# A vision tower's first gate from whole fp32 activations, its statistics read from PSUM, and 8 warming products in place of 29

### What is the reference?

```python
h = tok(x)                       # 1x1 conv, BN, relu -> 9 weights a pixel; 3x3 sum of the image by them
h = concatenate([cls_tok, h])    # (4, 4097, 64)
h = h + attn(layernorm(h))       # two linear state space scans (forward, backward), each through gelu
xf = layernorm(h).reshape(-1, 64)
H = gelu(xf @ W1 + b1)                          # 64 -> 256
probs = softmax(H @ Wg + bg)                    # 8 experts
assign = argmax(probs)
out = sum over e of where(assign == e, probs[:, e] * (H @ Wd[e] + bd[e]), 0)
return h + out.reshape(h.shape)
```

### What was edited?

- The first item's gate is computed straight in token layout: sixteen fp32 products with 128 x 128 blocks of the whole activations as weights and the 8 columns of Wg as moving data (`judge_whole`). Its `judge`, `keep_logits` and `turn_logits` go.
- ScalarE computes the first item's Gelus once, whole. The rounded part is a copy: two on VectorE (`part`, par 0), two on ScalarE (`round_whole`).
- The statistics of all items read PSUM, and `rest` waits for them. The Newton step of items 1 and 2 moves from VectorE to GpSimd.
- 8 warming products instead of 29. `turn_in(2)`, `hide(1, 0)` and `hide(1, 1)` go into the tile stream or later in it, and `judge(1)`, `turn_logits(1)` and the second gate's steps move one to two tiles later. The order of the three product banks changes.
- In `front` the last item's squares are one instruction, and VectorE sums them.

```diff
...
@@ -361,6 +361,8 @@
             vec.tensor_tensor(g.WgP[:, :, EX:2 * EX], g.Wg, g.WgP[:, :, 0:EX], ALU.subtract)
 
             k = CHUNKS % 2
+            v.wait_ge(squared, CHUNKS + 1)
+            vec.tensor_reduce(var[k][:], sq[:], AX.X, ALU.add).then_inc(summed, 1)
             v.wait_ge(newton, 5 * CHUNKS + 2)
             tt(corr[k][:], guess[k][:], guess[k][:], ALU.mult)
             stt(corr[k][:], corr[k][:], -0.5, var[k][:], ALU.mult, ALU.mult)
@@ -539,6 +541,9 @@
                     act.wait_ge(squared, p)
                 if p >= 2:
                     act.wait_ge(factored, p - 1)
+                if p == CHUNKS:
+                    nc.scalar.activation(sq[:].rearrange("p t f -> p (t f)"), pR[:], ACT.Square).then_inc(squared, 1)
+                    return
                 for t in range(2 * blocks(p)):
                     last = nc.scalar.activation(sq[0:rows(p), t, :], pR[0:rows(p), F * t:F * t + F], ACT.Square,
                                                 accum_out=var[p % 2][0:rows(p), t:t + 1])
...
@@ -845,7 +853,7 @@
 
     pH = lambda i, h: bank[4:6] if (i, h) == (0, 1) else bank[h:h + 1] if i == ITEMS - 1 else bank[0:2]
     pG = lambda i: bank[4:6] if i == 0 else bank[0:2]
-    pE = bank[4:7]
+    pE = (bank[6], bank[4], bank[5])
     pIdle = bank[6]
     pL = bank[7][:, 0:TILES * 2 * EX].rearrange("p (t v e) -> p t v e", t=TILES, v=2)
     pT = bank[7][0:TILES * EX, TILES * 2 * EX:TILES * 2 * EX + 128]
...
@@ -945,6 +954,14 @@
 
 
     LAST_PAIR = (1, TILES // 2 - 1)
+
+    def newton_done(i):
+
+        return 2 + 6 * i
+
+    def nth_part(i, h, par):
+
+        return 4 * i + (2 * par + h if i == 0 else pars(i) * h + par) + 1
 
     def item_quads(i):
         return slice(ITEM_Q * (1 - i), ITEM_Q * (2 - i))
@@ -1033,9 +1050,9 @@
                 pe.wait_ge(u_made, i + 1)
 
             if i == 1:
-                pe.wait_ge(activated, 2 + 4 * h)
+                pe.wait_ge(activated, nth_part(h, 0, 1))
             if i == 2:
-                pe.wait_ge(logits_kept, 2)
+                pe.wait_ge(logits_kept, 1)
             for value, weight in PARTS:
                 for par in range(pars(i)):
                     r = slice(F * par, F * par + F)
@@ -1045,10 +1062,20 @@
                     if (value, weight) == PARTS[-1]:
                         last.then_inc(hidden, 1)
 
+        def judge_whole():
+
+            for par in range(2):
+                for h in range(2):
+                    pe.wait_ge(activated, nth_part(0, h, par))
+                    for b in range(BLOCKS):
+                        last = nc.tensor.matmul(pL[:, 2 * b + par, 0, :], whole[:, h, par, 128 * b:128 * b + 128], g.Wg[:, h, :],
+                                                start=(par + h + b == 0), stop=(par + h + b == BLOCKS + 1), skip_group_check=True)
+            last.then_inc(judged, 1)
+
         def judge(i):
 
             for par in range(pars(i)):
-                pe.wait_ge(parted, 4 * i + pars(i) + par + 1)
+                pe.wait_ge(parted, nth_part(i, 1, par))
                 for value in range(2):
                     n = 2 * EX if value == 0 else EX
                     for h in range(2):
@@ -1057,10 +1084,9 @@
                 last.then_inc(weighed, 1)
 
         def turn_logits(i):
-            pe.wait_ge(logits_kept, i + 1)
-            if i >= 1:
-                pe.wait_ge(dv, GATE * (i - 1) + 2)
-                pe.wait_ge(gate_kept, i)
+            pe.wait_ge(logits_kept, i)
+            pe.wait_ge(dv, GATE * (i - 1) + 2)
+            pe.wait_ge(gate_kept, i)
             P = rows(i)
             for t in range(groups(i)):
                 last = nc.tensor.transpose(pL[0:P, t].rearrange("p v e -> p (v e)"), logits[:, t % 2, 128 * (t // 2):128 * (t // 2) + P],
@@ -1085,8 +1111,8 @@
             n = tile(i, t)
             if n >= NE:
                 pe.wait_ge(chosen, n - NE + 1)
-            else:
-                pe.wait_ge(logits_kept, 1)
+            if i == 0:
+                pe.wait_ge(parted, nth_part(0, 1, t % 2))
             P = rows(i)
             k = 0
             for h in range(2):
@@ -1112,19 +1138,19 @@
         leave(3, item_quads(1))
         leave_end()
         turn_in(1)
-        keep_warm(12)
         turn_out(0)
-        keep_warm(7)
+        keep_warm(5)
         hide(0, 0)
         hide(0, 1)
-        turn_in(2)
+        keep_warm(3)
+        judge_whole()
         turn_out(1)
-        keep_warm(10)
-        judge(0)
-        hide(1, 0)
-        turn_logits(0)
         for i, t in TILE_ORDER:
+            if i == 0 and t == 1:
+                turn_in(2)
             if i == 0 and t == 2:
+                hide(1, 0)
+            if i == 0 and t == 4:
                 hide(1, 1)
             speak(i, t)
             if i == 0 and t == 2:
@@ -1133,11 +1159,11 @@
                 add_bias(0)
             if i == 0 and t == 4:
                 turn_out(2)
-            if i == 0 and t == 5:
+            if i == 0 and t == 6:
                 judge(1)
-            if i == 0 and t == 6:
+            if i == 0 and t == 7:
                 turn_logits(1)
-            if i == 0 and t == 7:
+            if i == 1 and t == 0:
                 for h in range(2):
                     hide(2, h)
             if i == 1 and t == 1:
@@ -1162,7 +1188,7 @@
                 nc.scalar.activation(y[d][r][:, q], pY[2 * d + r][:, q], ACT.Gelu).then_inc(gelued, 1)
 
         def rest(i):
-            act.wait_ge(turned_in, i + 1)
+            act.wait_ge(counted, i + 1)
             nc.scalar.copy(hs[i][0:rows(i), 0:groups(i), :].rearrange("p t f -> p (t f)"),
                            pTurn[i][0:rows(i), 0:F * groups(i)]).then_inc(rested, 1)
 
@@ -1171,22 +1197,33 @@
             p, c = slice(0, F * pars(i)), slice(0, cols(i))
             nc.scalar.copy(u[i][0][p, c], pTurn[i][p, c]).then_inc(u_high, 1)
 
+        def activate_whole(h, par):
+
+            act.wait_ge(hidden, 2 * h + par + 1)
+            nc.scalar.activation(whole[:, h, par, :], pH(0, h)[par][:], ACT.Gelu, bias=g.b1[:, h:h + 1]).then_inc(activated, 1)
+
+        def round_whole(h, par):
+
+            act.wait_ge(activated, nth_part(0, h, par))
+            nc.scalar.copy(hid[0][0][:, h, par, :], whole[:, h, par, :]).then_inc(rounded, 1)
+
         def activate(i, h, some=(0, 1)):
 
             for par in some[0:pars(i)]:
-                n = 4 * i + pars(i) * h + par
-                act.wait_ge(hidden, n + 1)
+                n = nth_part(i, h, par)
+                act.wait_ge(hidden, n)
                 nc.scalar.activation(hid[i][0][:, h, par, :], pH(i, h)[par][:, 0:cols(i)], ACT.Gelu, bias=g.b1[:, h:h + 1])
-                if i >= 1:
-                    act.wait_ge(parted, 4 * (i - 1) + 2 * h + par + 1)
+                if i == 1:
+                    act.wait_ge(judged, 1)
+                act.wait_ge(parted, nth_part(i - 1, h, par))
                 nc.scalar.activation(whole[:, h, par, 0:cols(i)], pH(i, h)[par][:, 0:cols(i)], ACT.Gelu,
                                      bias=g.b1[:, h:h + 1]).then_inc(activated, 1)
 
         def keep_logits(i):
-            if i >= 1:
+            if i == 2:
                 act.wait_ge(judged, i)
             for par in range(pars(i)):
-                act.wait_ge(weighed, 2 * i + par + 1)
+                act.wait_ge(weighed, 2 * (i - 1) + par + 1)
                 last = nc.scalar.copy(logits[:, par, 0:cols(i)], pG(i)[par][0:2 * EX, 0:cols(i)])
             last.then_inc(logits_kept, 1)
 
@@ -1219,16 +1256,17 @@
         nc.scalar.activation(end_y[:, 1:2], pEnd[0:F, 0:1], ACT.Gelu).then_inc(gelued, 1)
         rest(1)
         high_u(0)
-        activate(0, 0)
-        activate(0, 1)
+        for par in range(2):
+            for h in range(2):
+                activate_whole(h, par)
+        for h in range(2):
+            round_whole(h, 1)
         high_u(1)
-        keep_logits(0)
-        activate(1, 0, (0,))
         tanh(0)
-        activate(1, 0, (1,))
         rest(2)
+        activate(1, 0)
+        keep_gate(0)
         activate(1, 1)
-        keep_gate(0)
         high_u(2)
         keep_logits(1)
         tanh(1)
@@ -1277,9 +1315,9 @@
 
         def statistics(i):
             P = rows(i)
-            v.wait_ge(rested, i + 1)
+            v.wait_ge(turned_in, i + 1)
             for t in range(groups(i)):
-                last = vec.bn_stats(stats[i][0:P, t, :], hs[i][0:P, t, :])
+                last = vec.bn_stats(stats[i][0:P, t, :], pTurn[i][0:P, F * t:F * t + F])
             last.then_inc(counted, 1)
             v.wait_ge(counted, i + 1)
             for t in range(groups(i)):
@@ -1289,15 +1327,18 @@
         def scale(i):
             P, T = rows(i), groups(i)
             x, guessed, c = (t[i][0:P, 0:T] for t in (var, guess, corr))
-
-            v.wait_ge(newton, 2 * i + 2)
-            vec.tensor_tensor(c, guessed, guessed, ALU.mult).then_inc(factored, 1)
-            v.wait_ge(factored, 3 * i + 1)
```

(76 more changed lines are left out.)

### Where does the old version spend its time?

How to read it: one execution, slowest core, us unless ns; L and a number is a source line. 1 busy time by engine, 2 the same in 40 slices (tenths; PEclk the granted TensorE clock), 3 DMA queues, 4 the chain that set the end, 5 groups by cost and what they waited for, 6 DMA issues and landing times.

```text
span 134.6 us, 1955 instructions; the slowest of 8 cores (133.4 to 134.6 us)
## 1 busy us (share of the span) xinstructions
PE 118.5 (88%) x636; PEld 85.5 (64%) x636; DVE 93.1 (69%) x248; ACT 59.1 (44%) x161; POOL 62.8 (47%) x115
## 2 busy tenths in 40 slices
PE   0258999999998997999999999997999999999850
PEld 0105887987976996568646978772665658746430
DVE  3876597787568627033999656557399978969983
ACT  3368856488593494410462441189655032000000
POOL 2748899979969768500000041600014261471470
PEclk9999999999999999999999999999999999999999
DMA  4995000000000000000000000000000001010101
GB/s 88 183 292 190 0 2 2 5 0 0 2 0 0 5 0 0 0 0 5 0 0 0 0 0 0 2 5 0 0 0 0 0 0 39 5 39 0 39 0 39
DMA packets 1531, 3.17 MB, mean 24 GB/s; under 512 B 178, under 2 KB 946, under 8 KB 1522
## 3 DMA queue, kind: packets, MB, share of 16 engines
q1 hardware_dynamic: 1522, 3.06, 8.2%
HBM read 2.53 MB, written 0.52 MB: 23 GB/s over the span
## 4 chain that ended last, share of the span: by engine, by line
PE 75%; ACT 8%; DVE 7%; DMA 3%; issue 2%; POOL 2%; SPq 0%; DVEq 0%; POOLq 0%
PE bank L1094 16%; PE bank L398 10%; PE bank L389 6%; PE bank L783 5%; PE bank L991 5%; DMA a_img<-in_image 3%; PE bank L380 3%; PE bank L1102 3%; PE bank L791 3%; PE bank L976 3%; PE bank L408 3%; PE bank L1042 3%; PE bank L1055 2%; PE bank L1019 2%; ACT b_hid L1179 2%
## 5 line engine op out<-in xcount | busy, mean ns | idle before, releaser
L324 DVE TENSOR_TENSOR a_prod<-bank,a_img 128x504 f32<-128x504 f32 (+1 forms) x36 | 23.6, 681 | 8.1 <-PE bank L389 8.0
L1094 PE MATMUL bank<-WdP,b_hid 128*128 128x512 f32 (+1 forms) x102 | 26.7, 406 | 0.0
L398 PE MATMUL bank<-consts,a_prod 128*128 128x128 f32 x144 | 21.9, 277 | 0.7 <-DVE a_prod L324 0.5
L398 PEld LDWEIGHTS bank<-consts,a_prod 128*128 128x128 f32 x144 | 18.2, 144 | 4.8 <-issue 2.3
L1094 PEld LDWEIGHTS bank<-WdP,b_hid 128*128 128x128 f32 (+1 forms) x102 | 17.6, 182 | 5.7 <-issue 1.1
L389 PE MATMUL bank<-a_ysb,a_conv 98*128 98x512 f32 x36 | 19.4, 549 | 2.0 <-DVE a_ysb L315 2.0
L1454 POOL TENSOR_SCALAR b_var<-b_mv 128x8 f32<-128x8 f32 (+1 forms) x3 | 1.0, 342 | 38.7 <-DVE b_mv L1286 38.7
L1365 DVE TENSOR_TENSOR b_ms<-bank,b_gate 128x512 f32<-128x512 f32 (+1 forms) x17 | 11.6, 682 | 1.9 <-PE bank L1094 1.4
L380 PE MATMUL bank<-a_img,small 128*96 128x512 f32 x8 | 5.9, 835 | 5.9 <-DMA a_img<-in_image 5.9
L962 POOL TENSOR_TENSOR b_quarter<-b_half 128x256 f32<-128x256 f32 (+1 forms) x8 | 5.9, 740 | 10.6 <-DVE b_half L1376 10.4
L389 PEld LDWEIGHTS bank<-a_ysb,a_conv 98*128 98x128 f32 x36 | 7.4, 209 | 4.0 <-issue 3.1
(11 more groups left out here) (218 smaller groups left out, 231.4 us busy)
## 6 DMA issues: line engine op xcount, KB each, us to landing
a_img<-in_image SPq DMA_DIRECT2D x1, 768.0 KB, 8.1
ffn<-in_ffn SPq DMA_DIRECT2D x1, 648.0 KB, 9.3
tokens<-b_res SPq DMA_DIRECT2D x4, 128.0 KB
a_img<-in_image SPq DMA_DIRECT2D x1, 320.0 KB, 4.6
a_ssm<-in_ssm SPq DMA_DIRECT2D x1, 320.0 KB, 8.4
consts<-in_consts SPq DMA_DIRECT2D x1, 196.0 KB, 4.9
bias<-in_bias SPq DMA_DIRECT2D x1, 128.0 KB, 9.7
small<-in_small SPq DMA_DIRECT2D x1, 90.5 KB, 2.6
```

The lines of the kernel that those rows point to most:

```text
L324: vec.tensor_tensor(prod[:, k, :, lo:hi], pW[k % NW][:].rearrange("p (r w) -> p r w", w=HW)[:, :, lo:hi], there[:, :, lo + dw:hi + dw], AL ...
L398: last = nc.tensor.matmul(pS[:, 128 * j:128 * j + 128], prod[:, k, 2 * j:2 * j + 2, :], g.ident, is_transpose=True, start=(k == 0 and j == ...
L1094: last = nc.tensor.matmul(pE[n % NE][0:P], hid[i][value][:, h, t % 2, 128 * (t // 2):128 * (t // 2) + P], WdP[weight][:, h, :], start=(k = ...
```

### How fast was the old version?

| | |
|---|---|
| Time, median of 3 runs | 136.69 us (136.63 to 136.95) |
| Profiled execution's own time | 136.74 us |
| Its span on the slowest core | 134.6 us (the 8 cores: 133.4 to 134.6) |
| TensorE (PE) products, busy | 118.5 us, 88% of the span |
| VectorE (DVE) | 93.1 us, 69% |
| GpSimd (POOL) | 62.8 us, 47% |
| ScalarE (ACT) | 59.1 us, 44% |
| Chain that ended last | TensorE 75%, ScalarE 8%, VectorE 7% |
| Tile products (L1094) | 102 products, 26.7 us |
| Warming products (L1102) | 29 products, 7.4 us |

### Faster or slower?

The kernel needs nearly the same time, 0.45% more.

The changed kernel took 137.68 us (median of 5, 137.48 to 137.92), the kernel before 136.95 us beside it (median of 5, 136.63 to 137.07). The ratio is 1.0045 with a 95% interval of 1.0023 to 1.0067: slower by about half a per cent, where 134.4 us was forecast. Ratios here leave out executions that lie more than 1.5% above the fastest of the same kernel.

What follows compares the result with a forecast made beforehand. TensorE was taken to bound the kernel from about 82 us; tiles starting near 92.8 instead of 96.18 us, less 0.9 us of moved hidden products, left 2.5 us, less 0.1 to 0.3 for waits: 134.4 us, range 133.4 to 135.9.

Steps and rivals of the forecast that it cites:

- the tile products begin 3.4 us sooner: Start of the tile stream: the tile products were to begin near 92.8 us instead of 96.18.
- hidden products moved into the tile stream: Second item's first hidden products, 0.9 us, move into the tile stream, which leaves a gain of 2.5 us.
- new waits: At the second item's gate: 0.1 to 0.3 us taken off the gain for waits that the change adds.
- The rounded copy: First item, after its turn to feature layout: the copy starts near 84.2 us instead of 85.63, 1.4 us gained.
- that TensorE sets the time: From about 82 us to the last product TensorE bounds the kernel, busy for 17.0 of 18.0 us in one stretch.
- The price of the gate products: First item's new gate: sixteen fp32 products with 32 weight loads of 128 columns take about 4 us.
- That the clock stays at 1.00: TensorE's granted clock was 1.00 in every stretch read and was taken to hold through gate and tiles.
- its strongest danger: As the tiles begin, the clock falls to 1.2 GHz, giving 138.7 us; chance of slower 0.08.
- an early stretch of short products: Early in the kernel: short products there kept clock 1.00, held as evidence against a clock fall.
- The size of the fall: At the first tiles: four tiles at 2.6 us instead of 1.5 cost 4.4 us if the clock falls.
- The squares' new form in the front part: Front: the removed tail of single squares and sums on ScalarE lies beside TensorE work and is given nothing.

### Why was the prediction wrong?

**The main cause.** The forecast was 134.4 us; the kernel took 137.68. The new gate's sixteen products, 32 passes in the trace, move only 8 columns each. They keep TensorE busy without a gap, yet the granted clock falls to 0.50 (1.2 GHz) before they end, on six of the eight cores of the profiled execution, for 3.4 or 6.8 us, just as the tile products begin. In each of the five executions five to seven cores had a mean clock under 0.985, where the kernel before had none under 0.989 in its profiled execution. The fall costs 3.1 us on the slowest core. With as many fp32 passes over 128 columns in place of 8 the kernel took 134.64 us and no core fell; with products of 512 columns in their place, 134.83 us. Both leave out the first item's gate.

**The sum without the fall: right in total, by two misses that cancel.** The forecast had the tile products begin 3.4 us sooner, gave back 0.9 us for hidden products moved into the tile stream and 0.1 to 0.3 us for new waits, and had 2.2 to 2.4 us left. Where the clock held, the stretch from the first item's turn to the last tile went from 52.74 to 50.35 us, 2.39 us less. But the tile products began 4.43 us sooner, a microsecond more than forecast, and the stretch from the first tile to the last grew by 2.04 us in place of 1.0 to 1.2. That the total agrees is luck. The rounded copy was to come 1.4 us earlier and came 1.5 earlier, and that TensorE sets the time held: it is busy for 32.41 of the 33.85 us of the tile stretch.

**What brought the gain.** The kernel before with nothing changed but 8 warming products in place of 29 took 51.06 us between the same two points on a core whose clock held, 1.7 us less than 52.74. So the remaining parts of the change together brought 0.7 us, and the narrow products among them cost 3.1 us on the slowest core.

**The price of the gate products: near.** 4 us for 32 weight loads was the forecast; at the full clock the products took 3.63 us and the loads beside them 3.77. The passes took 3.63 us with 8 moving columns and 3.73 with 128, so it was not the moving columns that set the time. The Trainium skill, "TensorE: Matmul & The Clock Gate", Part 2, Step-by-step, says that a weight load's time goes with its columns, whatever the rows. The two times fit that as far as they go; no run changed the weights' columns or rows.

**That the clock stays at 1.00: wrong, and this is the step that failed.** The forecast named the fall as its strongest danger and gave 138.7 us for it and a chance of 0.08 to the slower side. It set it aside because an early stretch of short products (62.5 to 65.5 us) had kept 1.00. That stretch was no fair witness, as these lines of the kernel before show:

```profile
62.50 1.19 PE L783 MATMUL bank<-u,LV 128*128 128x128 f32 x8
63.62 0.60 PE L803 MATMUL bank<-uC,carry 64*128 64x1 f32 x4
64.15 0.73 PE L791 MATMUL bank<-u,KI 128*128 128x128 f32 x4
64.72 0.39 PE L794 MATMUL bank<-u,KI 128*128 128x128 f32 x2
65.04 0.38 PE L981 MATMUL bank<-uC,carry 64*128 64x1 f32 x2
```

Two thirds of its time went to products of 128 columns, and those of one column came in groups of about half a microsecond, where the new gate has 3.6 us of 8 columns on end. With 128 moving columns in the gate's place the clock held at 1.00, and with 8 it did not.

**The size of the fall: somewhat less than named.** It was put at 4.4 us for four tiles at 2.6 us, which on top of 134.4 us makes 138.8 and not the 138.7 that it says; two tiles took 2.91 and 2.66 us on the slowest core, part of the gate products and a turn ran slow too, and 3.1 us were lost.

**The idle gap and the missing warming products: not the main cause.** With the 1.5 us gap filled by six more warming products the kernel took 137.24 us, and four to eight cores still fell in every execution. The old kernel with only 8 warming products took 136.53 us, 0.5% less than before, though one to four cores fell. The 21 further warming products thus cost that kernel more than they saved, and too few of them can let the clock fall without any narrow product. The narrow gate products beside all 29 warming products were not run.

**Busy time and the clock.** The Trainium skill, "TensorE: Matmul & The Clock Gate", Part 1, has two states of the clock, 2.4 GHz when TensorE has been busy and 1.2 GHz when it has been idle. The two levels are those of the trace. But busy time alone did not decide here: the slowest core shows products without a break for 5 us before the fall (2.00 of 2.00 us in each window), and the measurement decides.

**A new wait that was priced too low.** 0.1 to 0.3 us was allowed for new waits at the second item's gate. TensorE waits 0.83 us there for VectorE's last difference, which now stands behind a tile's sums (core 3 of the changed kernel):

```profile
104.63 0.94 DVE L1360 TENSOR_TENSOR b_hid<-b_whole,b_hid 128x512 fp32r<-128x512 f32 x1
...
105.62 1.10 PE L1082 MATMUL bank<-b_hid,WgP 128*16 128x512 f32 x4 [0.83 <-DVE b_hid L1360]
```

The net of 2.39 us already contains it, and it is the larger part of what the tile stretch grew beyond the forecast. No run took this wait away by itself, so what it costs in the end is open. The squares' new form in the front part moved nothing that can be seen: from the first product to the first item's turn it is 69.31 us before (core 4) and 69.22 to 69.61 after (cores 3, 4, 6).

### What carries over to other kernels?

When a product's weights are 128 columns wide and its moving data a few, do not take full busy time as a sign that the clock will hold: here a stretch of 3.6 us of such products let it fall on most cores, and the bill came in the wide products behind it. Moving 128 columns in their place cost 0.1 us and held the clock, while eight warming products mixed in took 1.8 us and did not (139.51 us). A kernel that widens these products and still computes its gate was not run. Look at the granted clock of every core and in several executions, since one undisturbed core says nothing of the slowest of eight. Compare the terms of a forecast one by one as well: a total that agrees can hide two that do not.

### What did the runs show that was not expected?

- The clock fell while TensorE was busy throughout, five microseconds after its last idle time; with 128 or 512 columns in their place no core fell (8 executions of 8 cores, none under a mean of 0.991).
- Which cores fall changes from execution to execution of one kernel. The length of the fall has two values: in the profiled execution 3.4 us on four cores (its end was at 94.7 us on core 1) and 6.8 us on two (98.2 us on core 6). In all five executions at least one core had a mean clock of 0.975 or less, as the two with the long fall do. Why a core is spared, and why the fall is long or short, was not tried.
